# A recurrent block with routed experts on one core: the slot rows filled in 20 transfers over two turns, slots found by maxima, the values taken out first and by ScalarE, the routing one turn later

## The edit

1. **Fills.** The zero rows stand in a buffer of two rows a partition (`zrow`, 128 x 2 x 274), so that one piece of a transfer is 2192 bytes and not 1096. The 11 MB of `rows_scratch` are filled in 20 transfers of 512 rows (561 KB) instead of 16 of 640 (685 KB): ten in turn 0 (one a step, two in the last two steps), ten in steps 0 to 4 of turn 1 (two a step), ahead of the fills of `y_scratch` there. The token numbers in them take one more VectorE instruction.
2. **Slots by maxima.** Slot numbers plus one, times the mask, and the four largest of 16 by MAX8: one multiply, 16 MAX8, one conversion, in place of a scan and four times three instructions. The largest logit comes from the first column of MAX8 instead of a reduce.
3. **Names at the end.** The tiles' experts are found in turn 4 with one tile to a partition (`own_tiles`), turned by TensorE and copied (`name_tiles`).
4. **V first and by ScalarE.** The outputs come in the order V0, V1, Z, K, LG, Q, G0, G1; ScalarE takes V0 and V1. Weights are prepared in the order in which they are needed, each projection waits only for its own (`LOW_PARTS`), and `ln1` comes first on ScalarE's queue; the other small vectors go to SyncE's queue, `ln2` and the expert bias behind x.
5. **Norms in parts.** The statistics and scales of batches 2 and 3 come after the first and the second step of the recurrence, and no longer before the first; GpSimd makes their rows after its products 0 and 1, and the six pieces of the MLP weights move from steps 1 to 6 to steps 2 to 7.
6. **Routing in turn two.** All eight steps of batch 0 run before the routing (`FIRST = U`), and four of batch 1 beside it. `STEP_ENDS` spreads the projections over all eight steps. TensorE's sums for the routing stand in step 2 of turn 1, the exponential after ScalarE's `value_half(0, 1)`. The scatters start at step 5 of turn 1, two a step, and are three a step from turn 2 on.

```diff
-        STEP_ENDS = [7, 11, 14, 17, 20, 24, 24, 24]
+        STEP_ENDS = [4, 7, 10, 13, 16, 19, 22, 24]
...
-                if b == 0 and u == 0:
+                if b == 0 and u == SCATTER_FROM:
                     pool.wait_ge(s["route_ready"], 1)
-                    pool.wait_ge(s["zero_fill"], 16 * NT)
-                if b is not None:
-                    scatter(2)
+                    pool.wait_ge(s["zero_fill"], 16 * FILLS)
+                if b is not None and (b > 0 or u >= SCATTER_FROM):
+                    scatter(2 if b == 0 else 3)
...
-            act.wait_ge(s["wa_in"], 64)
-            act.wait_ge(s["small_in"], 16 * NSMALL)
-            act.wait_ge(s["wv_ready"], 1)
+            act.wait_ge(s["ln1_in"], 16)
+            act.wait_ge(s["wqk_in"], 32)
...
+                fill_rows(1 if u < U - 2 else 2)
...
             next_banks(0)
             value_half(0, 1)
+            act.wait_ge(s["ex_in"], 1)
+            nc.scalar.activation(ex[:, :, :], prod[:, :, :], ACT.Exp).then_inc(s["exp_ready"], 1)
...
+                if a is not None:
+                    fill_rows(2)
...
-            FIRST = 6
+            FIRST = U
+            BESIDE = 4
             for u in range(FIRST):
                 for _ in recurrence(0, u):
                     pass
+                if u == 0:
+                    row_scales(TPB, 2 * TPB)
+                    statistics(2)
+                    statistics(3)
+                if u == 1:
+                    scales(2 * TPB, NT, 6 * TPB)
+                    row_scales(2 * TPB, NT)
...
-            for j in range(TOP):
-                step(nc.vector.scalar_tensor_tensor(out=pick[:, :, :], in0=cnt[:, :, :], scalar=float(j + 1),
-                                                    in1=Msel[:, :, :], op0=ALU.is_equal, op1=ALU.mult))
-                step(nc.vector.tensor_tensor(prod[:, :, :], pick[:, :, :], slot[:, :, :], ALU.mult))
-                step(nc.vector.tensor_reduce(slot_f[:, j, :], prod[:, :, :], AX.X, ALU.add))
-            nc.vector.tensor_copy(slot_u[:, :, :], slot_f[:, :, :]).then_inc(s["route_ready"], 1)
+            step(nc.vector.tensor_tensor(slot[:, :, :], slot[:, :, :], Msel[:, :, :], ALU.mult))
+            for t in range(NT):
+                nc.vector.max(s8[:, t, :], slot[:, t, :]).then_inc(s["dve_max"], 1)
+            nc.vector.tensor_scalar(slot_u[:, :, :], s8[:, :, 0:TOP], -1.0, None, ALU.add).then_inc(s["route_ready"], 1)
...
             def step_fn(a, b, c, u):
-                if a == 1 and u == 0:
+                if a == 1 and u < BESIDE:
                     pass
```

More of the change, by code:

```diff
@@ L63, in build_block @@
     assert USED_TILES == SLOT_TILES - 1
+    PAIR = 2
+    FILL_ROWS = 2 * PAIR * P
+    FILLS = SLOTS // FILL_ROWS
+    assert FILLS * FILL_ROWS == SLOTS and T % P == 0
     ROW = D + 2 + E
@@ L416, in load_values @@
             def load_values(b, u):
[L418 to L420 removed]
+                if u % 4 == 0:
+                    sp.wait_ge(vt_out[u // 4], 16 * (b + 2))
                 if b > 0 or u >= 2:
@@ L533, in _ @@
             pool.wait_ge(s["ln_ready"], 2)
-            for t in range(TPB, NT):
+            for t in range(TPB, 2 * TPB):
                 normed_rows(t)
@@ L613, in _ @@
             chain = sem_chain(act, s["act_chain"], 0)
+            with nc.allow_non_contiguous_dma(reason="a few hundred numbers"):
+                act.dma_start(ln1[:, :], ln1_w.rearrange("(c p) -> p c", p=P)).then_inc(s["ln1_in"], 16)
             act.dma_start(wk1[:, :, :], Wkg1.rearrange("(c p) n -> p c n", p=P)).then_inc(s["wz_in"], 16)
@@ L693, in _ @@
             act.sem_inc(s["oT_evac"], 2)
+            high_rows(0)
+            router_high()
+            take_out(0, V0_OUT)
+            gate_weights()
+            act.wait_ge(s["bz_neg"], 1)
+            act.wait_ge(s["bg_in"], 16 * KC)
+            for i in range(V1_OUT, OUTS):
+                take_out(0, i)
             act.wait_ge(s["zero_row"], 1)
-            high_rows(0)
-            act.wait_ge(s["bz_neg"], 1)
-            for i in range(OUTS):
-                take_out(0, i)
             high_rows(1)
@@ new lines, in qk_low, with dh_low @@
+            def qk_low(w):
+                for c in range(KC):
+                    dve.wait_ge(s["wprep_act"], c + 1)
+                    nc.vector.scalar_tensor_tensor(out=qk_view(w_a[:, 1, c, QC:QC + 2 * QK])[:, w], in0=qk_raw(c)[:, w],
+                                                   scalar=ln1[:, c:c + 1], in1=qk_view(w_a[:, 0, c, QC:QC + 2 * QK])[:, w],
+                                                   op0=ALU.mult, op1=ALU.subtract).then_inc(s["wprep_dve"], 1)
+            def dh_low(col, before):
+                for c in range(KC):
+                    dve.wait_ge(s["wprep_act"], before + c + 1)
+                    nc.vector.scalar_tensor_tensor(out=dh_view(c, 1, col), in0=dh_raw(c, col), scalar=ln1[:, c:c + 1],
+                                                   in1=dh_view(c, 0, col),
+                                                   op0=ALU.mult, op1=ALU.subtract).then_inc(s["wprep_dve"], 1)
@@ new lines, in decay_low, with router_low @@
+            def decay_low():
+                dve.wait_ge(s["wprep_act"], 2 * KC)
+                for c in range(KC):
+                    nc.vector.scalar_tensor_tensor(out=hk_view(w_a[:, 1, c, ZC:ZC + QK], False), in0=hk_view(Zp[:, c, :], True),
+                                                   scalar=ln1[:, c:c + 1], in1=hk_view(w_a[:, 0, c, ZC:ZC + QK], False),
+                                                   op0=ALU.mult, op1=ALU.subtract).then_inc(s["wprep_dve"], 1)
+            def router_low():
+                dve.wait_ge(s["wprep_act"], 3 * KC + 1)
+                nc.vector.tensor_tensor(rw[:, 1, :, :], RWp, rw[:, 0, :, :], ALU.subtract).then_inc(s["wprep_dve"], 1)
@@ L943, in _ @@
             nc.vector.tensor_scalar(sumk[:, P - H:P], head_m[:, :], 0.0, KS, ALU.is_equal, ALU.mult).then_inc(s["const_dve"], 1)
-            for c in range(1, B):
-                statistics(c)
-            for i in range(OUTS):
-                take_out(0, i)
-            scales(TPB, NT, TPB + NT)
+            dve.wait_ge(s["zero_slot"], 1)
+            nc.vector.tensor_scalar(zero_token.bitcast(I32), zero_token.bitcast(I32), P - 1, T, ALU.bitwise_and,
+                                    ALU.bitwise_or).then_inc(s["zero_row"], 1)
+            statistics(1)
+            scales(TPB, 2 * TPB, 3 * TPB)
             low_rows(1)
@@ L984, in recurrences_beside_routing @@
             def recurrences_beside_routing():
-                for a, u in ((0, FIRST), (0, FIRST + 1), (1, 0), (1, 1)):
-                    yield from recurrence(a, u)
+                for u in range(BESIDE):
+                    yield from recurrence(1, u)
                     yield
@@ L1231, in project @@
                     pe.wait_ge(s["evac_dve"], len(DVE_NTH) * q + DVE_NTH[before])
+                if q >= 0 and before in (V0_OUT, V1_OUT):
+                    pe.wait_ge(s["vt_ready"], 2 * q + (before - V0_OUT + 1))
                 if i == LG_OUT:
@@ L1328, in step_fn @@
                             last.then_inc(s["tpo_ready"], 1)
+                    if b == B - 1 and u == 1:
+                        pe.wait_ge(s["own_ready"], 1)
+                        nc.tensor.transpose(M[3][0:1, 0:P], own[:, 0:1], ident[:, :]).then_inc(s["own_turned"], 1)
                     if u == 4:
```

244 lines of the change are left out of this document (125 added, 119 removed).

## The computation

```python
xn = _layernorm(x)
s = _L0_attn_ref(xn, ...)      # gated linear recurrence, then an MLP of width 704
g = _silu(_L0_ffn_ref(xn, ...))# 16 experts of width 224, the best 4 of each token
return x + s * g
# in s, after rmsnorm with ln1_w: q, k (16 heads of 8), v (16 heads of 16), gk, g
def step(S, inp):
    qt, kt, vt, gt = inp
    S = S * jnp.exp(gt)[..., None] + kt[..., None] * vt[..., None, :]
    return S, jnp.einsum('bhk,bhkd->bhd', qt, S)
# o normed per head, times silu(g), @ Wo, residual, rmsnorm, silu(x@W1)*(x@W3) @ W2, residual
# in ffn: logits = x @ router_w.T + expert_bias; scores = softmax(logits)
top_w, top_idx = jax.lax.top_k(scores, 4);  top_w = top_w / top_w.sum()
out = sum over the 4 of top_w * (silu(x@gate) * (x@up)) @ down
```

## The kernel as it stood

| | |
|---|---|
| median of 3 runs | 567.38 us (566.24 to 567.48) |
| the profiled execution | 564.95 us, span 563.0 us |
| busy | PE 441.6, PEld 259.6, DVE 338.5, ACT 229.2, POOL 291.2 us |
| first step of the recurrence | 39.0 us |
| routing begins, turn 1's first own step | 79.3 us, 124.4 us |
| turn 2 begins, turn 3, end of the last recurrence | 163.3, 212.9, 261.5 us |

### One profiled run, no edit

The page is one execution under the profiler, slowest core; times in us unless marked ns, Lnnn a source line. Parts: engine busy times, 40 slices in busy tenths (PEclk is TensorE's granted clock), DMA queues, the critical chain, the costliest instruction groups (busy, mean ns, idle before and its releaser), DMA issues.

```text
span 563.0 us, 8833 instructions
## 1 busy us (share of the span) xinstructions
PE 441.6 (78%) x2188; PEld 259.6 (46%) x2189; DVE 338.5 (60%) x611; ACT 229.2 (41%) x517; POOL 291.2 (52%) x221
## 2 busy tenths in 40 slices
PE   1579960413569798699898989999999999999755
PEld 1234320101223364246465457767767767777522
DVE  4765877999989989996674643333333333333107
ACT  0537543200133133113444525655656556565402
POOL 4053595146758568666730004665666656566610
PEclk9999996655759899899999999999999999999969
DMA  8445888845645244431997925666776766665496
GB/s 254 127 121 175 305 325 293 274 141 173 187 124 191 69 141 140 130 106 50 324 353 197 222 84 124 115 112 104 107 117 106 115 98 113 103 111 59 56 256 210
DMA packets 78473, 90.29 MB, mean 160 GB/s; under 512 B 7689, under 2 KB 66665, under 8 KB 78441
## 3 DMA queue, kind: packets, MB, share of 16 engines
q1 hardware_dynamic: 47584, 54.82, 33.3%
q0 software_dynamic: 14448, 19.34, 20.5%
q10 hardware_dynamic: 16408, 15.73, 8.6%
HBM read 50.66 MB, written 39.21 MB: 160 GB/s over the span
## 4 chain that ended last, share of the span: by engine, by line
PE 56%; DVE 18%; issue 10%; DMA 7%; POOL 4%; ACT 3%; ACTq 2%; DVEq 0%; POOLq 0%; SPq 0%
PE mm_ps L319 33%; PE sum_ps L319 11%; DVE st L968 4%; DVE kv L960 3%; PE turn_ps L1281 3%; PE mm_ps L1379 3%; POOL qs L541 3%; DMA y_scratch<-y,X 2%; DMA rows_scratch<-zrow 2%; DMA eb<-n_L_ffn_expert_bias_dram 2%; PE sum_ps L1252 2%; ACTq L645 1%; DVE ghead L1120 1%; PE mm_ps L1418 1%; DVE ghead L276 1%
## 5 line engine op out<-in xcount | busy, mean ns | idle before, releaser
L598 POOL DMA_INDIRECT y_scratch<-y,X x79 | 123.2, 1559 | 126.2 <-ACT y L824 90.4
L319 PE MATMUL mm_ps<-w_gu,xT 128*128 x474 | 102.5, 352 | 1.6 <-DVEq L1168 1.6
L541 POOL TENSOR_TENSOR qs<-st,q_sb 128x1024 f32<-128x1024 f32 x32 | 75.4, 2356 | 49.0 <-DVE st L968 31.3
L1080 DVE TENSOR_TENSOR xT<-turn_ps,xT 128x256 f16<-128x256 f32 x79 | 33.5, 425 | 86.7 <-ACT xT L735 86.7
L319 PE MATMUL sum_ps<-wd,hT 112*128 x316 | 81.3, 380 | 0.0
L570 POOL DMA_INDIRECT rows_scratch<-rows,slot_u x64 | 64.0, 1001 | 27.2 <-issue 15.3
L319 PE MATMUL mm_ps<-an2T,w 128*128 128x512 f16 x264 | 65.5, 405 | 13.3 <-DVE h_mlp L1089 10.8
L968 DVE TENSOR_TENSOR_SCAN st<-sum_ps,kv 128x512 f32<-128x512 f32 x64 | 75.1, 1209 | 1.0
L1252 PE MATMUL sum_ps<-qs,sumk 128*32 128x512 f32 x128 | 38.2, 709 | 38.6 <-POOL qs L541 36.8
L319 PEld LDWEIGHTS mm_ps<-w_gu,xT 128*128 128x128 f16 x474 | 46.0, 97 | 32.6 <-issue 2.9
L1173 DVE SCALAR_TENSOR_TENSOR h<-mm_ps,X,sl 128x224 f32<-128x224 f32 x79 | 35.6, 451 | 40.6 <-ACT sl L808 40.6
(11 more groups left out here) (172 smaller groups left out, 537.2 us busy)
## 6 DMA issues: line engine op xcount, KB each, us to landing
vrep<-v_scratch SPq DMA_DIRECT2D x64, 256.0 KB
rows_scratch<-zrow ACTq DMA_DIRECT2D x16, 685.0 KB, 11.5
X<-rows_scratch SPq DMA_DIRECT2D x80, 137.0 KB, 2.6
w_gu<-y_scratch SPq DMA_DIRECT2D x16, 256.0 KB, 4.8
y_scratch<-zrow ACTq DMA_DIRECT2D x6, 640.0 KB, 5.9
w_gu<-in_L_ffn_gate_proj_dram SPq DMA_DIRECT2D x16, 224.0 KB, 7.1
w_gu<-in_L_ffn_up_proj_dram SPq DMA_DIRECT2D x16, 224.0 KB, 7.3
wd<-in_L_ffn_down_proj_dram SPq DMA_DIRECT2D x1, 3136.0 KB, 17.9
```

The source lines that it names most:

```text
L319: last = nc.tensor.matmul(out_ap, lhsT, rhs, start=(n == 0), stop=(n == len(pairs) - 1))
L541: nc.gpsimd.tensor_tensor(qs[:, u % 2, :, :], st[:, u % 2, :, :], pair_bc(q_sb[:, TOK(a)]), ALU.mult).then_inc(s["qs_ready"], 1)
L598: nc.gpsimd.indirect_dma_start(y_dram[u % 2], bass.IndirectOffsetOnAxis(ap=X[:, u, TOKEN_C:TOKEN_C + 1].bitcast(U32), axis=0), y[:, u, :], ...
L1080: nc.vector.tensor_tensor(xT[:, u % 2, 1, :, :].rearrange("p c n -> p (c n)"), PS[u % 2][:, 0:KC * P], xT[:, u % 2, 0, :, :].rearrange("p ...
```

## Timing with the edit

Change in run time: -2.6%.

The changed kernel takes 551.49 us in the median of four runs (550.13 to 554.02). Four runs of the kernel before on the same chip took 566.81 us (564.75 to 567.48). The ratio is 0.9741, with a 95% interval from 0.9694 to 0.9788. The forecast was 552.5 us. The profiled execution took 550.13 us, with a span of 547.9; it was the shortest of the four, whose spans go up to 551.8.

A forecast was written before the change was run, and what follows sets the result against it. VectorE was taken to bound 79.3 to 262.5 us, TensorE the projections before and the last 300.5. Profiled: 564.95 - 15.9 (head norm earlier) + 1.0 (turns 2 and 3) + 0.3 (transpose) = 550.4; median 552.8, stated 552.5, range 547 to 558.

The forecast's parts named there:

- The start: Up to the first kv: 33.4 us instead of 39.0, a gain of 5.6, bounds 2 and 7.0.
- Turn 0: First kv to the routing's bias add: 49 us instead of 40.3, low end 45, high end 57.
- 18/24 of 37.2 us, 28 us, with two more read-outs, 2 us: TensorE's work left in turn 0 after x's parts of batch 2 at 52.3 us, ending at 82.4.
- the "packed" rival: Turn 0 takes 45 us and the K bank is ready: 4 + 2 less, 546.5 us; chance 0.10.
- The routing: Bias add to head norm, all on VectorE: 33.1 us instead of 52.1.
- The picks: In the routing: twelve instructions, count and largest logit gone, a multiply and 16 MAX8 added; net 4.5 us, 4.8 with gaps.
- the names: Between slots and head norm: 5.2 us gone, coming back short in turn 4, where VectorE is idle half the time.
- The K bank's wait: VectorE's wait inside the head norm, 4.02 us: 2.0 left, the middle of an issue, bounds 0 and 9.3.
- Turn 1: From the head norm on: the same work, 131.35 to 163.3 before, with fewer scatters beside it.
- the 2.5 us a turn: Allowance either way for which of VectorE's short instructions are caught beside a GpSimd product.
- Turns 2 and 3: GpSimd's third scatter a step, 20 us of work in two turns, mostly covered: 1.0 us added for both.
- The fills: Remaining 7.8 MB done at 129 us, before GpSimd needs them at about 134: nothing added, 5 us to spare.

The follow-up runs named there:

- e3: Changed kernel with the small vectors back on ScalarE's queue and a wait for all of them before the first weights; 553.70 us, ratio 0.9763.
- e9: Changed kernel with GpSimd's product ahead of its decay sum, scales of batches 2 and 3 left behind the second step; 547.17 us, ratio 0.9618.
- e8: Changed kernel with scales of batches 2 and 3 before the recurrence's second step and GpSimd's product ahead of its decay sum; 543.44 us, ratio 0.9586.
- e1: Changed kernel with the four largest slots again picked by a scan and four times three instructions; 554.38 us, ratio 0.9777.
- e6: Changed kernel with the names of the 80 slot tiles found on one partition right behind the routing; 554.87 us, ratio 0.9797.
- e2: Changed kernel with two scatters a step in turns 1 to 3 and four in turn 4; 551.44 us, ratio 0.9729.
- e5: Changed kernel with the routing again after six steps of batch 0 and projections spread over six steps; 555.54 us, ratio 0.9801.

## Looking back

### Why the prediction was right

The median came out 1.0 us under the forecast. The mechanism was the one described in the main, but two terms missed by 2.5 and 3.1 us and cancelled, which was luck. Point by point:

- **The start.** Forecast 5.6 us, measured 6.0. The links came out near to those in the text too: first projection 15.86 (15.3 forecast), logits 23.41 (23.4), second scales 28.4 (28.4), first kv 33.04 (33.4). The values did not come back late. e3 shows that 3 us at the first kv are still there at the head norm (3.6) in the profiled execution.
- **Turn 0.** This is the term that was mis-sized: 49 forecast, 52.1 measured, inside its range of 45 to 57. The first half of its step held: the parts of batch 2 were forecast at 52.3 us and were there at 52.45. The failing half is "18/24 of 37.2 us, 28 us, with two more read-outs, 2 us": 30.1 forecast, 32.7 measured. It took TensorE's stream as free of waits once the rows were there. GpSimd's queue was not read for it: TensorE waited 2.14 us in a read-out for product 5, held behind a decay sum, and its twelve matmuls behind that wait ran at a granted clock of 0.66. With that order turned the term is 29.4 (e9) and 28.1 us (e8), and e8's 44.9 for turn 0 is the "packed" rival's 45.
- **The routing.** Forecast 33.1, measured 32.65. The picks were worth 4.4 (e1; 4.8 forecast with gaps), the names 3.1 in the form of e6 and 5.2 in that of before. The K bank's wait was 1.86 and 2.0 was forecast, but for another reason: the 2.0 stood for an issue in the middle, and ScalarE was held in no issue there. It is the rest of 2.29 us in which ScalarE takes out the gate, does two pieces of the row norm and fills the bank. That this comes near the forecast was luck too.
- **Turn 1.** Taken as unchanged at 32.0, measured 29.5. The head norm's second instruction alone, 2.79 us in the earlier trace rows and 0.20 here, is 2.6 us less, the whole of the gain. In the earlier trace rows a product of GpSimd ran beside it; here GpSimd stood idle from 111.76 to 127.06. That is about the 2.5 us a turn that were allowed for this. This gain and the loss in turn 0 cancel, and only so the sum at turn 2 (15.9 forecast, 16.0 measured) is closer than its terms.
- **Turns 2 and 3.** One us forecast, 0.5 measured; VectorE waited for no product there, and e2 shows the third scatter hidden. GpSimd was busy 40.4 and 41.4 us, a little under the 42 forecast.
- **The fills.** The first scatter was forecast at 134 us without a wait for a fill, and it starts at 134.28, 0.18 us behind a product. The cover was larger than the 5 us forecast: the last two fills were issued from 110.2 to 113.6, and no transfer of this tile took over 13.3 us to land, so they were there by 127.

The rule weighed there, "DMA: Bandwidth & Descriptors", section Bandwidth, of the Trainium skill, would have had the smaller transfers run slower. (In the profile's unit they are 548 KB against 685; the 561 KB of the text are the same bytes in thousands.) Here the smaller ones landed after 6.1 us where the larger ones took 11.5, and 319 GB/s were moved in the stretch where they are densest. The size was not changed alone, so this does not contradict the rule; no loss from it is to be seen.

### What to carry to other kernels

When work moves from a place where every engine waits for one (the routing, VectorE) to a place where another sets the end (turn 0, TensorE), count what it costs at the new place too: here two steps were worth 9.2 us in the routing, and 5.7 of them were paid again in turn 0 (e5). Where the bounding engine needs something of a helper engine, read the helper's queue in order: one instruction that waits for a third engine holds back all that is behind it, and putting the independent instruction first gave 4.5 us of turn 0 here, and 4.3 in the median. Where the path is one engine's chain, an instruction taken out is worth its duration and its gap in that path (e1, e6).
